# The projection stage of a delta-rule attention layer in small steps with a new order, with two filter taps moved from VectorE to GpSimd

### What does this kernel compute?

```
xn = layernorm(x)
q_in = silu(causal_dwconv(xn @ Wq, wq_conv))     # 4 taps per channel
k_in = silu(causal_dwconv(xn @ Wk, wk_conv))
v_in = silu(causal_dwconv(xn @ Wv, wv_conv))
beta = sigmoid(xn @ Wb)
q, k = l2norm(q), l2norm(k)                      # per head of 64 channels
inv  = -(kb @ k.T) * strict_lower                # blocks of 32 tokens
res_gate = sigmoid(xn @ Wres + bres)
```

### What was edited?

- All engines' loops are rewritten so that each body handles one step and pieces of neighbouring steps, in a finer order. On PE the fourth k/v transpose and the small matmuls of step n-1 come first, then the projection of step n+1, and then the Gram blocks, the k/v transposes, the x transposes and the row sums of step n in an alternating order. ACT and DVE are cut into the same pieces.
- For slices 4 and 5 (the two halves of v) tap j = 2, the last that was added, is left to POOL: one multiplication into a new tile `tap_tmp` and one addition into `acc`, for each slice. DVE has 16 taps per step instead of 18.
- The layer norm's subtract-and-scale on DVE becomes a scalar_tensor_tensor with rstd broadcast along the free axis; it was a tensor_scalar.
- The semaphore counts that were started ahead are replaced by waits that are left out where the value is not positive.

```diff
+        tap_tmp = sb("tap_tmp", [P, 2, ST])
...
-        LN_STEPS, SMALL_STEPS, TAP_STEPS = 2 * SUB, 4, (KC - 1) * NM
+        LN_STEPS, SMALL_STEPS, TAP_STEPS = 2 * SUB, 4, (KC - 1) * NM - 2
...
         def over(eng, body):
 
-            body(0, False)
-            with eng.Fori(0, NB - 3) as i:
-                body(i + 1, False)
-            body(NB - 2, False)
-            body(NB - 1, True)
...
+            for n in range(-5, 4):
+                body((n, n // 2, n % 2))
+            with eng.Fori(0, NST // 2 - 5) as i:
+                for u in range(2):
+                    body((i * 2 + 4 + u, i + 2, u))
+            for n in range(NST - 6, NST + 2):
+                body((n, n // 2, n % 2))
...
+            def last_tap(X, m):
+
+                n, b, u = X
+                pool.wait_ge(proj_free, n * NM + m + 1)
+                pool.tensor_tensor(tap_tmp[:, m % 2, :], pre[u][:, m, KC - 2:KC - 2 + ST],
+                                   taps[:, m, KC - 2:KC - 1].broadcast_to([P, ST]), ALU.mult).then_inc(tap_made, 1)
+                pool.wait_ge(tap_made, n * 2 + m + 1 - NM + 2)
+                pool.wait_ge(tap_step, n * TAP_STEPS + (KC - 3) * NM + m + 1)
+                pool.tensor_tensor(acc[u][:, m, :], acc[u][:, m, :], tap_tmp[:, m % 2, :], ALU.add)\
+                    .then_inc(last_taps, 1)
+
+            def body(X):
+                before, here, ahead3, ahead5 = shifted(X, -1), shifted(X, 0), shifted(X, 3), shifted(X, 5)
+                if ahead3:
+                    rstd_of(ahead3)
+                if here:
+                    last_tap(here, 4)
+                    last_tap(here, 5)
+                    square(here)
+                if before:
+                    norms(before)
+                if ahead5:
+                    load_x(ahead5)
...
                 for s in range(SUB):
-                    ins = dve.tensor_scalar(xn[u][:, s, :], xin[u][:, s, :], mv[u][:, s, 0:1], rstd[u][:, s:s + 1],
-                                            ALU.subtract, ALU.mult)
+                    ins = dve.scalar_tensor_tensor(xn[u][:, s, :], xin[u][:, s, :], mv[u][:, s, 0:1],
+                                                   rstd[u][:, s:s + 1].broadcast_to([P, D]), ALU.subtract, ALU.mult)
...
+            def body(X):
+                before, here, ahead, ahead3 = shifted(X, -1), shifted(X, 0), shifted(X, 1), shifted(X, 3)
+                if ahead3:
+                    statistics(ahead3)
+                if here:
+                    convolve(here, 0, 0, 3)
+                    convolve(here, 0, 3, NM)
+                    convolve(here, 1, 0, 3)
+                    convolve(here, 1, 3, NM)
+                    convolve(here, 2, 0, 2)
+                if ahead:
+                    halo(ahead)
+                if before:
+                    take_small(before)
+                if ahead3:
+                    normalize(ahead3)
+                if before:
+                    scalars(before)
+                if here:
+                    convolve(here, 2, 2, 4)
+
             over(dve, body)
...
+            def body(X):
+                before, here, ahead, ahead2 = shifted(X, -1), shifted(X, 0), shifted(X, 1), shifted(X, 2)
+                if before:
+                    copy_kv(before, 3)
+                if ahead:
+                    evacuate_proj(ahead, 0)
+                if before:
+                    tanh_of(before)
+                if ahead:
+                    evacuate_proj(ahead, 1)
+                if here:
+                    silu(here, 0)
+                if ahead:
+                    evacuate_proj(ahead, 2)
+                    evacuate_proj(ahead, 3)
+                if here:
+                    silu(here, 1)
+                if ahead:
+                    evacuate_proj(ahead, 4)
+                if here:
+                    silu(here, 2)
+                    copy_gram(here)
+                if ahead:
+                    evacuate_proj(ahead, 5)
+                if here:
+                    copy_kv(here, 0)
+                    copy_kv(here, 1)
+                if ahead2:
+                    evacuate_x(ahead2, 0)
+                if before:
+                    take_scales(before)
+                if here:
+                    take_rows(here)
+                if ahead2:
+                    evacuate_x(ahead2, 1)
+                if here:
+                    copy_kv(here, 2)
+
             over(act, body)
...
+            def body(X):
+                before, here, ahead, ahead2 = shifted(X, -1), shifted(X, 0), shifted(X, 1), shifted(X, 2)
+                if before:
+                    turn_kv(before, 3)
+                    turn_small(before)
+                if ahead:
+                    project(ahead, 0)
+                    project(ahead, 1)
+                    project(ahead, 2)
+                    project(ahead, 3)
+                    project(ahead, 4)
+                    project(ahead, 5)
+                if here:
+                    gram_blocks(here)
+                    turn_kv(here, 0)
+                if ahead2:
+                    turn_x(ahead2, 0)
+                if here:
+                    turn_kv(here, 1)
+                    rows(here)
+                if before:
+                    turn_scales(before)
+                if here:
+                    turn_kv(here, 2)
+                if ahead2:
+                    turn_x(ahead2, 1)
+
             over(pe, body)
```

More of the change, by code:

```diff
@@ L162, in phase_project, with shifted, since @@
         scale_evac = sem("scale_evac")
-        stored_xnT, stored_qkT, stored_kv, stored_diag = (
-            [sem(f"stored_{what}{i}") for i in range(2)] for what in ("xnT", "qkT", "kv", "diag"))
+        stored_xnT, stored_qkT, stored_kv, stored_diag, stored_scale = (
+            [sem(f"stored_{what}{i}") for i in range(2)] for what in ("xnT", "qkT", "kv", "diag", "scale"))
+        last_taps = sem("last_taps")
+        tap_made = sem("tap_made")
         waits_passed = sem("waits_passed1")
-        LN_STEPS, SMALL_STEPS, TAP_STEPS = 2 * SUB, 4, (KC - 1) * NM
-        DIAG_DMAS = NBLK + 1
+        LN_STEPS, SMALL_STEPS, TAP_STEPS = 2 * SUB, 4, (KC - 1) * NM - 2
         block = ctx.enter_context(nc.Block())
-        def over(eng, body):
-            body(0, False)
-            with eng.Fori(0, NB - 3) as i:
-                body(i + 1, False)
-            body(NB - 2, False)
-            body(NB - 1, True)
[L179 to L183, removed]
+        def shifted(X, d):
+            n, b, u = X
+            if isinstance(n, int):
+                return (n + d, (n + d) // 2, (n + d) % 2) if 0 <= n + d < NST else None
+            return (n + d, b + (u + d) // 2, (u + d) % 2)
+        def over(eng, body):
+            for n in range(-5, 4):
[5 more added lines that the diff above has]
+                body((n, n // 2, n % 2))
+        def since(eng, semaphore, value):
+            if not isinstance(value, int) or value > 0:
+                eng.wait_ge(semaphore, value)
         n_early = NM + NM + 2
@@ L210, in _ @@
                              pad[:, c:c + 1, :].broadcast_to([P, BLK, PAD])).then_inc(pad_out, 16)
[L212 to L234, removed]
@@ L236, in store_scale, with store_xnT, store_qk @@
-            def store_scale(n, b, u):
-                sp.wait_ge(scale_evac, n + 2)
+            def store_xnT(X):
+                n, b, u = X
+                sp.wait_ge(x_evac, n * 2 + 2)
+                sp.sem_inc(waits_passed, 1)
+                sp.dma_start(xnT_d[bass.ds(n, 1)].rearrange("a p c t -> p (a c) t"), xnT[u][:, :, :])\
+                    .then_inc(stored_xnT[u], 16)
+            def store_qk(X):
+                n, b, u = X
+                sp.wait_ge(act_ready, n * 3 + 2)
+                sp.sem_inc(waits_passed, 1)
+                sp.dma_start(qkT_d[bass.ds(n, 1)].rearrange("a p c t -> p (a c) t"), qkvT[u][:, 0:4, :])\
+                    .then_inc(stored_qkT[u], 16)
@@ new lines, in store_diag @@
+            def store_diag(X):
+                n, b, u = X
+                sp.wait_ge(gram_free, n + 1)
+                sp.sem_inc(waits_passed, 1)
+                for c in range(NBLK):
+                    rows = (u * NBLK + c) * SUB * H
+                    sp.dma_start(diag_d[bass.ds(b, 1), rows:rows + SUB * H].rearrange("a r i j -> i (a r) j"),
+                                 gram[u][c * BLK:(c + 1) * BLK, :, :, :].rearrange("i s h j -> i (s h) j"))\
+                        .then_inc(stored_diag[u], 16)
@@ new lines, in store_kv, with store_scale @@
+            def store_kv(X):
+                n, b, u = X
+                sp.wait_ge(kv_free, n * 4 + 4)
+                sp.sem_inc(waits_passed, 1)
+                sp.dma_start(v_d[:, bass.ds(n * SUB, SUB), :], v_tok[u][:, :, :]).then_inc(stored_kv[u], 16)
+                sp.dma_start(k_d[bass.ds(n, 1)].rearrange("a p s d -> p (a s) d"), k_tok[u][:, :, :])\
+                    .then_inc(stored_kv[u], 16)
+            def store_scale(X):
```

(228 more changed lines are left out.)

130 lines of the change are left out of this document (13 added, 117 removed).

### What did one profiled run look like?

How to read it: one execution, slowest core, us unless ns; L and a number is a source line. 1 busy time by engine, 2 the same in 40 slices (tenths; PEclk the granted TensorE clock), 3 DMA queues, 4 the chain that set the end, 5 groups by cost and what they waited for, 6 DMA issues and landing times.

```text
span 2811.0 us, 73473 instructions
## 1 busy us (share of the span) xinstructions
PE 2411.4 (86%) x22820; PEld 1790.9 (64%) x22820; DVE 2148.1 (76%) x5766; ACT 1504.6 (54%) x3973; POOL 1848.9 (66%) x1494
## 2 busy tenths in 40 slices
PE   5888888888248758599999999999999999999997
PEld 2444444444147757477777777777777777777775
DVE  5778877887694899467877777787777778777774
ACT  3666666666114324255555555555655555655552
POOL 2555555554688883057777777777777777777775
PEclk9999999999669888699999999999999999999996
DMA  9444544453899988534434444434444433444431
GB/s 330 169 147 161 166 160 155 158 173 125 231 253 269 266 224 233 138 74 107 94 97 97 103 106 106 95 100 94 101 106 106 97 98 94 100 106 106 99 92 38
DMA packets 643082, 391.86 MB, mean 139 GB/s; under 512 B 425210, under 2 KB 591811, under 8 KB 636867
## 3 DMA queue, kind: packets, MB, share of 16 engines
q1 hardware_dynamic: 613458, 332.03, 44.6%
q10 hardware_dynamic: 22704, 34.75, 3.7%
q0 software_dynamic: 6848, 24.24, 3.1%
HBM read 239.14 MB, written 151.78 MB: 139 GB/s over the span
## 4 chain that ended last, share of the span: by engine, by line
PE 49%; DVE 4%; issue 3%; ACT 2%; POOL 0%; SPq 0%; DVEq 0%; DMA 0%; POOLq 0%; ACTq 0%
PE rec_bank L1869 6%; PE rec_bank L1810 5%; PE rec_bank L1902 4%; PE rec_bank L1912 4%; PE rec_bank L1945 4%; PE rec_bank L1851 3%; PE rec_bank L1881 3%; PE rec_bank L1947 3%; PE rec_bank L1994 3%; PE rec_bank L1936 2%; PE rec_bank L1856 2%; PE rec_bank L1891 2%; ACT resid L1676 2%; PE rec_bank L1840 1%; PE rec_bank L1827 1%
## 5 line engine op out<-in xcount | busy, mean ns | idle before, releaser
L370 DVE SCALAR_TENSOR_TENSOR acc<-pre,taps,acc 128x512 f32<-128x512 f32 x576 | 421.4, 803 | 2.6 <-ACT acc L456 0.9
L821 PE MATMUL mix_bank<-chan,toep 128*128 128x128 f32 x1024 | 225.1, 304 | 157.3 <-ACT short L772 63.0
L529 PE MATMUL bank<-xnT,w_qkv 128*128 128x512 f32 x768 | 350.1, 608 | 4.0 <-ACT acc L456 2.6
L285 POOL TENSOR_TENSOR token_tab<-small,small_exp 128x32 f32 (+1 forms) x32 | 184.3, 5759 | 204.1 <-DVE small L375 204.1
L1290 POOL TENSOR_TENSOR roots<-ssq,half_exp 128x24 f32<-128x24 f32 x64 | 277.8, 4341 | 20.7 <-DVE ssq L1411 20.7
L821 PEld LDWEIGHTS mix_bank<-chan,toep 128*128 128x128 f32 x1024 | 170.4, 209 | 164.7 <-issue 115.1
L1676 ACT ACTIVATE resid<-rec_bank 64x256 f32<-64x256 f32 x256 | 96.9, 378 | 318.8 <-PE rec_bank L1869 313.4
L529 PEld LDWEIGHTS bank<-xnT,w_qkv 128*128 128x128 f32 x768 | 142.1, 192 | 185.7 <-issue 110.0
L1270 POOL TENSOR_TENSOR mixed<-short,w_short 128x512 f32<-128x512 f32 x64 | 66.7, 1043 | 234.8 <-DVE w_short L1532 234.8
L761 ACT ACTIVATE chan<-time_buf 128x512 f32<-128x512 f32 x64 | 70.7, 1108 | 274.9 <-PE mix_bank L822 140.8
L822 PE MATMUL mix_bank<-chan,toep 128*72 128x112 f32 x1024 | 195.4, 275 | 0.0
(11 more groups left out here) (218 smaller groups left out, 6972.1 us busy)
## 6 DMA issues: line engine op xcount, KB each, us to landing
toep<-pad_d SPq DMA_DIRECT2D x256, 200.0 KB, 6.3
qkT_d<-qkvT SPq DMA_DIRECT2D x32, 1024.0 KB, 4.3
qkT<-qkT_d SPq DMA_DIRECT2D x64, 512.0 KB, 3.7
pad_d<-pad SPq DMA_DIRECT2D x2, 8448.0 KB, 40.5
xin<-in_x POOLq DMA_DIRECT2D x32, 512.0 KB, 5.4
xnT_d<-xnT SPq DMA_DIRECT2D x32, 512.0 KB, 5.5
v_d<-v_tok SPq DMA_DIRECT2D x32, 512.0 KB, 5.2
k_d<-k_tok SPq DMA_DIRECT2D x32, 512.0 KB, 6.0
```

Source lines behind the costliest of these rows:

```text
L285: pool.tensor_tensor(token_tab[:, bass.ds(n * SUB, SUB), 0:2 * H], small[:, :, 0:2 * H], small_exp[:, :, :], ALU.pow).then_inc(pow_ready, 1)
L370: dve.scalar_tensor_tensor(acc[u][:, m, :], pre[u][:, m, j:j + ST], taps[:, m, j:j + 1], acc[u][:, m, :], ALU.mult, ALU.add).then_inc(tap_ ...
L529: ins = pe.matmul(proj_bank[m % 2][:, :], w_qkv[:, c, m * P:(m + 1) * P], xnT[u][:, c, :], start=(c == 0), stop=(c == CD - 1))
L821: pe.matmul(sums, toep[t][:, c, kind, 0:P], chan[u][:, c, :], start=True, stop=True)
```

### What were the times without the change?

| quantity | value |
|---|---|
| time, median of 3 | 2823.2 us (2821.09 to 2825.55) |
| profiled execution | 2812.66 us, span 2811.0 us |
| projection stage in that trace | from the start to about 720 us |
| busy share of the whole span | PE 86%, DVE 76%, POOL 66%, ACT 54% |
| one DVE filter tap (L370), mean | 803 ns, 576 of them, 421.4 us in all |
| powers for the norms on POOL (L285), mean | 5759 ns, 32 of them |
| squares on POOL (L299), mean | 3601 ns, 32 of them |

### Faster or slower?

Change in run time: +0.72%.

The changed kernel takes 2844.86 us (median of 5, 2838.8 to 2847.8) against 2823.2 us before (median of 5, 2818.44 to 2826.34). The ratio is 1.0072, 95% interval 1.0053 to 1.0091: it is 0.7% slower, little, but clear of the noise.

The account below looks back on a forecast made before the run. In the projection stage DVE would come to 17.4 - 1.3 + 3.6 = 19.7 us, some 20.9 with the squares, PE to 18.3 plus 1.5; expected 20.5 us a step, 0.87 less in about 31 steps, so 2796 us, range 2750 to 2840.

Parts of the forecast that it names:

- no engine was full and the hand-overs could be filled: Projection stage: PE busy 171.6, DVE 163.2, POOL 113.0 of 200 us; hand-overs make up 3 us a step, many filled.
- 18.3 us of work and 1.5 us of waits: PE in a projection step: 18.3 us of work plus about 1.5 us of waits left, mostly for the squares.
- a streaming POOL operation stops DVE's taps: DVE's taps: a two-input streaming POOL operation stops them; the tap meeting the squares takes 2.98 us, undisturbed 0.67 us.
- the four POOL operations cost DVE 3.6 us, at 0.9 us each: Four new POOL operations a step, about 0.9 us each by the squares' rate: 3.6 us in which DVE may stand.
- two taps fewer save DVE 1.3 us: DVE's taps in a projection step: two fewer save 1.34 us of DVE's 17.4 us.
- the squares might take 1.2 us of it back by meeting taps in every step: POOL's squares against DVE's taps: DVE comes to some 20.9 us instead of 19.7 us if they meet every step.
- from DVE's sum to the step: Projection step: from DVE at 19.7 us, or some 20.9 us with the squares, to an expected 20.5 us a step.
- The way named for the other side: POOL operations stop DVE fully and POOL waits behind taps: about 22.5 us a step, 2858 us; chance of slower 0.23.

### Why was the prediction wrong?

The main cause of the measured outcome is that POOL's four streaming tap operations hold up DVE, which sets the length of a step. With the taps alone put back on DVE the kernel took 2745.8 us, 2.8% less than before the change; with four like operations added there on POOL that nobody reads it took 2848.1 us, and the normalize on DVE went from 1.67 to 5.22 us a step; with powers of about the same length on POOL it took 2753.8 us. The new order by itself takes the kernel from 2819.4 to 2736.0 us, and the taps on POOL, together with the two-tensor form of the normalize, more than give it back: the taps cost 99 us with that form (2745.8 to 2844.9 us) and 88 us with the tensor_scalar (2736.0 to 2824.0 us).

- *That no engine was full and the hand-overs could be filled: right.* With the order alone PE is busy 194.6 of 200 us and a step takes 18.6 us on average, against 21.3 us before. The prediction left PE 18.3 us of work and 1.5 us of waits; the waits nearly vanished, so this gain was put too low.
- *That a streaming POOL operation stops DVE's taps: right, but too narrow.* It stops the normalize in either form: the four instructions take 5.2 us as scalar_tensor_tensor and 3.7 us as tensor_scalar, for 1.7 and 1.4 us undisturbed. The Trainium skill, "SBUF — State Buffer", sections "SBUF: two separate sides" and "Who interferes with whom", says that a VectorE instruction with two SBUF inputs contends with a GpSimd instruction that reads SBUF, that tensor_scalar can enter a mode that contends too, and that the loser fully blocks. The traces agree on who is stopped: both forms are, and the statistics, with one input, run their 1.40 us beside the squares; in which mode the tensor_scalar ran, no run here shows.
- *That the four POOL operations cost DVE 3.6 us, at 0.9 us each: the cost came out, the length and the place did not.* They take 1.03 to 1.28 us each, 4.8 us together, and draw the normalize out by 3.5 us a step. They meet it and not the taps, because POOL's queue puts them behind rstd, which is what lets the normalize begin.
- *That two taps fewer save DVE 1.3 us, and that the squares might take 1.2 us of it back by meeting taps in every step: right, and they take back all of it.* 14 taps take 12.2 us instead of 9.4 us, since SiLU, and so the squares, now follows DVE's last tap of the step, and the next taps begin 1.8 us after that. With all 18 taps on DVE the squares fall partly beside the statistics, and the taps of a step take 13.6 us in both kernels. Moving the two taps saved nothing.
- *The step that failed: from DVE's sum to the step.* The prediction added DVE up to 19.7 us, and to 20.9 us with the squares; the trace shows 186.9 of 200 us, that is 20.9 us in a step of 22.4. The prediction then took 20.5 us for the step and 2796 us for the time: it counted the squares only in part, and put DVE's own waits at nothing beside the sum. In the new order these waits are in series with DVE's work. They had been 3.9 us a step before the change (21.3 less 17.4 us of work) and fell to 1.4 us and not to nothing: 1.1 us for rstd in each step, and 0.3 us between instructions of its own. 20.9 + 1.4 = 22.3 us. That the sum of 20.9 us was met so closely is in part luck, since it had no term for the form of the normalize. The way named for the other side, every operation stopping DVE fully and about 22.5 us a step, is what came; its 2858 us was 13 us too high, since it counted 31 full steps and the last ones are shorter, and the range ended 5 us below the measured 2844.9 us.
- *What the form of the normalize costs alone:* about 10 us where POOL makes no taps (2745.8 against 2736.0 us, steps of 18.86 against 18.57 us on average), some 20 us where it does (2844.9 against 2824.0 us). The prediction gave it no term.

### What carries over to other kernels?

Work moved from DVE to POOL can be paid twice if both stream from SBUF: look in the timeline for the DVE instructions that will run beside it, and charge DVE up to the whole length of the POOL operation; here 4.8 us of POOL operations put 3.5 us of stops on DVE. Ask, too, what else the saved work shifts: the 1.3 us of taps taken off DVE were lost again because the squares then met other taps. Look at the queue of the receiving engine: an operation put right behind the one that releases DVE meets DVE in every step. Whether another place in POOL's queue would have cost less was not tested. And when an engine's own work comes near the length of the step, its remaining waits must be added to its sum, not set against it.

### What was not expected of the hardware?

- The 128x4 sum on POOL in front of rstd takes 0.2 us alone and 2.57 us in the new order; it ends 0.1 us after DVE's run of 14 taps has ended (318.02 against 317.96), so POOL did not get in between DVE's instructions, issued back to back. In the kernel before, the same sum came through in 0.65 us beside such a run, 0.06 us after the end of a first tap that the squares had drawn out to 2.97 us. Why it got in there is open. In the new order DVE pays for it: rstd's power (1.03 us) starts only after the sum, and DVE waits 1.1 us for it in every step. By an estimate from these rows (315.45 + 0.2 + 1.03 and 0.1 us between the two), rstd would otherwise be ready at 316.8 us, before the taps end; POOL's tap operations might then meet the taps instead, and what that costs was not run.
- POOL's powers do not stop DVE for their length. With all taps on DVE, 14 taps took 10.85 us beside the 5.88 us power of the norms, 1.5 us over their 9.4, and the squares ahead of it account for that much (they end at 330.03 us in the step read, 1.7 us after the taps began at 328.33 us). The rule of the Trainium skill, "SBUF — State Buffer", section "SBUF: two separate sides", that the pair of ports which DVE and POOL share is held for a whole instruction, is not seen for them.
- In the changed kernel the granted clock of TensorE is 0.92 over 200 us, and 1.00 in the kernel with the order alone. In a step of the changed kernel PE stood idle for 2.47 us ahead of the Gram blocks, and the row sums after them took 1.93 us at a granted clock of 0.50 (1.2 GHz), where they take 1.06 us at 1.00 (2.4 GHz). DVE, which sets the step, waited from 200 to 600 us only for rstd (20.2 us) and for results of its own (5.8 us), never for PE. So the clock was no part of the cause.
